# Attention with a row-maximum search on eight cores: the products with V of two steps grouped, and the search given a ring of four banks

### Which function is being tuned?

```python
# L0, for x of 16 x 96 x 1024 tokens, 8 heads of 12 channels, after a group norm
qkv = jnp.einsum('bnc,oc->bno', xt, w_qkv)
attn = jnp.einsum('bhnd,bhmd->bhnm', q, k) * SCALE
attn = jax.nn.softmax(attn, axis=-1)
out = jnp.einsum('bhnm,bhmd->bhnd', attn, v)
out = jnp.einsum('bnc,oc->bno', out, w_proj) + b_proj
# x = x + L0(gn(x)); then x = x + L1(gn(x)), top 2 of 4 experts for each token
```

### What was edited?

The products with V of two steps are issued one behind the other in every second slot (in the last three slots of step work each by itself again), and the probabilities have three buffers in place of two. The search goes round four banks, MISC being the fourth, and each small job of slots 8 to 63 takes one place in that ring, in the order of issue. Within a slot the search product now stands before the score product, and small jobs after slot 63 stand behind the fourth score product in place of the third.

```diff
+PROB_BUFS = 3
+def products_in(slot):
+    a = attended(slot)
+    if not a:
+        return ()
+    if a > ALL - HG:
+        return (a - 1,)
+    return () if a % 2 else (a - 2, a - 1)
...
+SEARCH_RING = (MXB, MXB + 1, MXB + 2, MISC)
+def search_ring():
+    at, _ = misc_jobs(True)
+    order = []
+    for slot in range(UNIT, ALL):
+        for i in range(HG):
+            order.append(("search", searched(slot) + i))
+            if i == 2:
+                order += at.get(slot, ())
+    return order
+RING_ORDER = search_ring()
+RING_PLACE = {user: p for p, user in enumerate(RING_ORDER)}
+def bank_of(*user):
+    return SEARCH_RING[RING_PLACE[user] % len(SEARCH_RING)] if user in RING_PLACE else MISC
...
-        probs = sb("probs", [P, 2, HG, HALF])
+        probs = sb("probs", [P, PROB_BUFS, HG, HALF])
...
+                def left_by(user):
+                    if user[0] == "search":
+                        pe.wait_ge(max_done, user[1] + 1)
+                    else:
+                        pe.wait_ge(misc_out, number[user] + 1)
+                def ring_free(user):
+                    p = RING_PLACE[user]
+                    if p >= len(SEARCH_RING):
+                        left_by(RING_ORDER[p - len(SEARCH_RING)])
+                    elif SEARCH_RING[p] == MISC:
+                        pe.wait_ge(misc_out, number["v", 0, 1] + 1)
+                    else:
+                        pe.wait_ge(max_done, SHARED - RING + p + 1)
                 def turn(*job):
                     wait(pe, misc_out, number[job])
+                    if job in RING_PLACE:
+                        ring_free(job)
+                    elif job == ("max", NUNITS - 1):
+                        left_by(last_in_ring(MISC))
...
-                    if m < SHARED + ROT:
-                        pe.wait_ge(max_done, SHARED - RING + m % ROT + 1)
-                    else:
-                        pe.wait_ge(max_done, m - ROT + 1)
-                    pe.matmul(ps[:, MXB + m % ROT, :], Qs[0:PAIRS, b, half, g, h, qt * P:(qt + 1) * P],
+                    ring_free(("search", m))
+                    pe.matmul(ps[:, bank_of("search", m), :], Qs[0:PAIRS, b, half, g, h, qt * P:(qt + 1) * P],
...
                     for j in range(HG):
+                        if slot < ALL:
+                            score_m(slot, j)
                         if a is not None:
                             score_t(a, j)
-                        if slot < ALL:
-                            score_m(slot, j)
-                        if a and j:
-                            prob_v(a - 1, j)
-                        if j == 2:
+                        if j:
+                            for step in products_in(slot):
+                                prob_v(step, j)
+                        if j == (2 if slot < ALL else HG - 1):
                             do_jobs(slot)
...
-                                wait(act, pv_done, a - 1)
+                                wait(act, pv_done, a - PROB_BUFS + 1)
...
-                            nc.scalar.activation(probs[:, a % 2, j, :], ps[:, SCORE_BANKS[HG * a + j], :], ACT.Exp,
+                            nc.scalar.activation(probs[:, a % PROB_BUFS, j, :], ps[:, SCORE_BANKS[HG * a + j], :], ACT.Exp,
```

More of the change, by code:

```diff
@@ L108, in tile_before @@
     before = [n for n in range(i) if SCORE_BANKS[n] == SCORE_BANKS[i]]
[L109 to L112, removed]
+    return before[-1] if before else None
 def acc_slot(hh):
@@ L179, in misc_jobs, with last_in_ring @@
     return at, {job: n for n, job in enumerate(ordered)}
+SEARCH_RING = (MXB, MXB + 1, MXB + 2, MISC)
[12 more added lines that the diff above has]
+    return SEARCH_RING[RING_PLACE[user] % len(SEARCH_RING)] if user in RING_PLACE else MISC
+def last_in_ring(bank):
+    return [user for p, user in enumerate(RING_ORDER) if SEARCH_RING[p % len(SEARCH_RING)] == bank][-1]
 def wait(eng, sem, value):
@@ L233, in attention_mixture_kernel @@
         q_later = on[1][0:C]
-        raise_by = probs[:].rearrange("p t h n -> p (t h) n")
+        raise_by = probs[:, 0:2].rearrange("p t h n -> p (t h) n")
         MR = HG * QT
@@ L589, in mean @@
                     turn("mean", r)
-                    pe.matmul(ps[0:C, MISC, 0:GRP * HALVES * 6], same[:],
+                    pe.matmul(ps[0:C, bank_of("mean", r), 0:GRP * HALVES * 6], same[:],
                               placed[:, r].rearrange("c t k -> c (t k)"), start=True, stop=True).then_inc(misc_ready, 1)
@@ L641, in v @@
                         kt = i * n + k
-                        mm = pe.matmul(ps[:, MISC, k * C:(k + 1) * C], xn[:, b, kt * P:(kt + 1) * P], wv_sb[:],
+                        mm = pe.matmul(ps[:, bank_of("v", b, i), k * C:(k + 1) * C], xn[:, b, kt * P:(kt + 1) * P], wv_sb[:],
                                        start=True, stop=True)
@@ L660, in max_ @@
                     turn("max", m)
-                    pe.transpose(ps[0:rows, MISC, 0:P], negm[m % 2][:, 0:rows], identity[:]).then_inc(misc_ready, 1)
+                    pe.transpose(ps[0:rows, bank_of("max", m), 0:P], negm[m % 2][:, 0:rows], identity[:]).then_inc(misc_ready, 1)
                 def proj(hh):
@@ L667, in proj @@
                     turn("proj", hh)
-                    pe.matmul(ps[0:C, MISC, :], wp_sb[:], on[hh % HALVES][:],
+                    pe.matmul(ps[0:C, bank_of("proj", hh), :], wp_sb[:], on[hh % HALVES][:],
                               start=True, stop=True).then_inc(misc_ready, 1)
@@ L771, in score_t @@
                     bank = SCORE_BANKS[i]
-                    score, searched = tile_before(i)
+                    score = tile_before(i)
                     if score is not None:
                         pe.wait_ge(exp_done, score + 1)
-                    elif searched is not None:
-                        pe.wait_ge(max_done, searched + 1)
+                    elif i >= LATE:
+                        left_by(last_in_ring(bank))
                     for n in range(QT // tiles):
@@ L807, in prob_v @@
                     several = QT // tiles
-                    todo = {1: (0,), 2: (1,), 3: (2, 3)}[part] if several == QT else (0,) if part == (2 if a < LATE // HG else 3) else ()
+                    todo = {1: (0,), 2: (1,), 3: (2, 3)}[part] if several == QT else (0,) if part == (2 if a < LATE // HG - 1 else 3) else ()
                     if part == 1:
@@ L821, in prob_v @@
                             mm = pe.matmul(ps[VW * j:VW * (j + 1), ACC, tile * P:tile * P + queries],
-                                           V[b][:, kt, HG * g + j, :], probs[:, a % 2, j, n * queries:(n + 1) * queries],
+                                           V[b][:, kt, HG * g + j, :], probs[:, a % PROB_BUFS, j, n * queries:(n + 1) * queries],
                                            start=a % HSTEPS == 0 and n == 0, stop=a % HSTEPS == HSTEPS - 1)
@@ L957, in v @@
                     n = KT // 2
-                    src = ps[:, MISC, 0:n * C].rearrange("p (k h d) -> p k h d", k=n, d=D)
+                    src = ps[:, bank_of("v", b, i), 0:n * C].rearrange("p (k h d) -> p k h d", k=n, d=D)
                     for g in range(UNITS):
@@ L973, in max_ @@
                     wait(act, mparts_ready, PARTS * m)
-                    nc.scalar.copy(mts[0:rows], ps[0:rows, MISC, 0:P]).then_inc(misc_out, 1)
+                    nc.scalar.copy(mts[0:rows], ps[0:rows, bank_of("max", m), 0:P]).then_inc(misc_out, 1)
                 def turn_(b):
@@ L1064, in run_pass @@
                             act.wait_ge(st_ready, HG * a + j + 1)
-                            nc.scalar.activation(probs[:, a % 2, j, :], ps[:, SCORE_BANKS[HG * a + j], :], ACT.Exp,
+                            nc.scalar.activation(probs[:, a % PROB_BUFS, j, :], ps[:, SCORE_BANKS[HG * a + j], :], ACT.Exp,
                                                  scale=SCALE).then_inc(exp_done, 1)
-                        if j == 2:
-                            if a and a % HSTEPS == 0:
-                                copy_acc(a // HSTEPS - 1)
+                        if j == 2 and a and a % HSTEPS == 0:
+                            copy_acc(a // HSTEPS - 1)
+                        if j == (2 if slot < ALL else HG - 1):
                             do_jobs(slot)
@@ L1168, in mean @@
                     left("mean", r)
-                    nc.vector.bn_aggr(mv[:, r], ps[0:C, MISC, 0:GRP * HALVES * 6]).then_inc(misc_out, 1)
+                    nc.vector.bn_aggr(mv[:, r], ps[0:C, bank_of("mean", r), 0:GRP * HALVES * 6]).then_inc(misc_out, 1)
                     dve.wait_ge(misc_out, number["mean", r] + 1)
@@ L1206, in proj @@
                     left("proj", hh)
-                    nc.vector.tensor_tensor(X[:, b, cols], ps[0:C, MISC, :], X[:, b, cols], ALU.add).then_inc(misc_out, 1)
+                    nc.vector.tensor_tensor(X[:, b, cols], ps[0:C, bank_of("proj", hh), :], X[:, b, cols], ALU.add).then_inc(misc_out, 1)
                     dve.wait_ge(misc_out, number["proj", hh] + 1)
```

(2 more changed lines are left out.)

### What did one profiled run look like?

The page is one execution under the profiler, slowest core; times in us unless marked ns, Lnnn a source line. Parts: engine busy times, 40 slices in busy tenths (PEclk is TensorE's granted clock), DMA queues, the critical chain, the costliest instruction groups (busy, mean ns, idle before and its releaser), DMA issues.

```text
span 265.5 us, 3794 instructions; the slowest of 8 cores (263.7 to 265.5 us)
## 1 busy us (share of the span) xinstructions
PE 249.5 (94%) x1308; PEld 87.3 (33%) x1308; DVE 192.2 (72%) x407; ACT 166.5 (63%) x334; POOL 50.6 (19%) x66
## 2 busy tenths in 40 slices
PE   5899289999999999999999999999999999999992
PEld 1344123332334323332232233223224232256451
DVE  3749275989877888879898887989895352637752
ACT  2598124777677786767678776776778767702520
POOL 6180059606700200400020040002003100001100
PEclk9999858999999999999999999999999999999798
DMA  6343653401481261100000010000001000000102
GB/s 158 74 64 76 177 144 95 133 2 57 132 207 54 69 180 27 44 1 2 0 2 5 2 41 0 2 0 3 6 0 43 4 0 0 0 2 0 59 5 68
DMA packets 8795, 12.88 MB, mean 48 GB/s; under 512 B 3696, under 2 KB 5712, under 8 KB 8408
## 3 DMA queue, kind: packets, MB, share of 16 engines
q1 hardware_dynamic: 8336, 12.43, 17.9%
q10 hardware_dynamic: 432, 0.12, 0.3%
HBM read 8.72 MB, written 3.00 MB: 44 GB/s over the span
## 4 chain that ended last, share of the span: by engine, by line
PE 84%; SPq 5%; DMA 4%; DVE 2%; issue 2%; ACT 1%; ACTq 0%; DVEq 0%
PE ps L821 24%; PE ps L779 23%; PE ps L797 19%; PE ps L735 4%; PE ps L885 3%; SPq L386 2%; DMA Ks<-k_first_scratch 2%; PE ps L701 2%; PE ps L654 2%; DMA place<-in_ident 2%; PE ps L712 2%; PE ps L668 1%; SPq L404 1%; PE ps L694 1%; PE ps L642 1%
## 5 line engine op out<-in xcount | busy, mean ns | idle before, releaser
L1348 DVE TENSOR_REDUCE hm<-ps 128x1 f32<-128x512 f32 x224 | 139.6, 683 | 28.7 <-PE ps L797 28.5
L1065 ACT ACTIVATE probs<-ps 128x512 f32<-128x512 f32 x256 | 132.7, 600 | 40.2 <-PE ps L779 40.1
L779 PE MATMUL ps<-Qs,Ks 111*128 111x512 bf16 x256 | 93.8, 381 | 0.4 <-ACT probs L1065 0.4
L797 PE MATMUL ps<-Ks,Qs 108*128 108x512 bf16 x224 | 86.4, 389 | 6.1 <-issue 5.8
L821 PE MATMUL ps<-probs,V 128*32 128x512 f32 x512 | 68.2, 605 | 0.0
L779 PEld LDWEIGHTS ps<-Qs,Ks 111*128 111x128 bf16 x256 | 24.4, 98 | 67.6 <-ACT probs L1065 44.8
L1465 POOL TENSOR_TENSOR mparts<-mts,ones 16x128 bf16<-16x128 f32 x16 | 6.2, 390 | 147.8 <-ACT mts L974 147.1
L797 PEld LDWEIGHTS ps<-Ks,Qs 108*128 108x128 bf16 x224 | 21.9, 98 | 36.0 <-DVE hm L1348 15.9
L821 PEld LDWEIGHTS ps<-probs,V 128*32 128x32 f32 x512 | 10.1, 108 | 24.2 <-ACT probs L1065 22.9
L1198 DVE CUSTOM_DVE_ANT_0 probs<-ps,probs 128x512 f32<-128x512 f32 x16 | 10.2, 688 | 3.8 <-ACT probs L1020 2.3
L1233 DVE TENSOR_SCALAR parts_all<-ps,b_sb 128x512 f32<-128x512 f32 x6 | 4.5, 751 | 9.8 <-PE ps L701 9.8
(11 more groups left out here) (127 smaller groups left out, 182.9 us busy)
## 6 DMA issues: line engine op xcount, KB each, us to landing
Qs<-q_scratch SPq DMA_DIRECT2D x18, 144.0 KB
Ks<-k_scratch SPq DMA_DIRECT2D x6, 288.0 KB
Ks<-k_first_scratch SPq DMA_DIRECT2D x4, 288.0 KB
Qs<-q_first_scratch SPq DMA_DIRECT2D x6, 144.0 KB
q_scratch<-parts_all SPq DMA_DIRECT2D x3, 288.0 KB, 8.1
X<-in_x SPq DMA_DIRECT2D x4, 192.0 KB, 4.1
den<-r_scratch SPq DMA_DIRECT2D x3, 256.0 KB
Ks<-parts_all SPq DMA_DIRECT2D x8, 72.0 KB
```

The source lines that it names most:

```text
L779: mm = pe.matmul(ps[:, bank, n * queries:(n + 1) * queries], Ks[0:ROWS, b, g, j, kt * P:(kt + 1) * P], Qs[0:ROWS, b, half, g, j, tile * P: ...
L797: pe.matmul(ps[:, MXB + m % ROT, :], Qs[0:PAIRS, b, half, g, h, qt * P:(qt + 1) * P], Ks[0:PAIRS, b, g, h, kh * HALF:(kh + 1) * HALF], sta ...
L1065: nc.scalar.activation(probs[:, a % 2, j, :], ps[:, SCORE_BANKS[HG * a + j], :], ACT.Exp, scale=SCALE).then_inc(exp_done, 1)
L1348: nc.vector.tensor_reduce(hm[u % 2][:, h, qt, kh:kh + 1], ps[:, MXB + n % ROT, :], AX.X, ALU.max).then_inc(max_done, 1)
```

### How fast was the old version?

| what | before |
|---|---|
| time, median of 3 | 267.7 us |
| profiled execution, its own time | 267.31 us |
| span of its slowest core | 265.5 us (the others from 263.7) |
| TensorE busy in the span | 249.5 us (94%) |
| VectorE, ScalarE busy | 192.2 us (72%), 166.5 us (63%) |
| mean granted clock of TensorE, slowest core | 0.971 |
| share of the chain that ended last: TensorE, DMA queue, DMA, VectorE | 84%, 5%, 4%, 2% |
| VectorE busy from 140 to 160 us | 17.71 us |

### Did it help?

Faster: a run takes 1.5% less time than it did.

The changed kernel takes 264.8 us (median of 5) against 267.7 us; the ratio is 0.985, with a 95% interval from 0.981 to 0.989, so it is faster by 1.1 to 1.9%. Some executions of any kernel here run in a slower state, so every ratio compares the means of the fast executions alone, 264.2 and 268.2 us in this case, and not the two medians. The later kernels were each compared with the kernel before timed beside them: its median was 268.3 us then, and 269.2 us beside the kernels with two places for each transpose and with half the maxima and one step in every slot. The changed kernel's profiled execution took 264.88 us, with a span of 263.1 us on the slowest core (258.7 to 263.1 us over the eight).

The account below looks back on a forecast made before the run. TensorE was taken to bound the stretch from 60 to 240 us. Grouping 30 pairs of V products gains at most 6.6 us, new waits cost 2.6, sum -4.0 us: 263.7 us, range 260.5 to 268.5.

Parts of the forecast that it names:

- The price of a group of V products: TensorE, each slot: V products cost 1.09 us, a second step right behind about 0.87; 0.22 us saved per pair.
- New waits of TensorE for ScalarE and VectorE: Bursts of eight score and eight search products: 0.1 us of waits in each of 26 pairs beside search, 2.6 us.
- the way to a slower kernel: VectorE's other work or a job's ring place tops the burst: 0.4 us in 26 pairs, 271.5 us; slower by over 0.5%: 0.18.
- the likeliest case: Whole kernel: 6.6 us gained by grouping less 2.6 us of new waits, predicted 263.7 us.
- The fourth bank: Search ring in the burst: with four banks, the eighth search product is as tight as the eighth score product.
- Four pairs behind the end of the search: After the search: four of the 30 pairs, each counted at 0.22 us saved.
- A clock of 2.4 GHz from 60 to 240 us: TensorE from 60 to 240 us: busy nearly all the time at the full 2.4 GHz.

Follow-up runs that it names:

- the other six kernels of the table: Before; against it: one step a slot 0.995, three search banks with pairs 1.028, half maxima with pairs 0.970 or one step 0.990; two places per transpose, not compared.

### Why the time moved as it did, and where the forecast was right and wrong

The kernel became faster by 1.5% (ratio 0.985, 0.981 to 0.989; medians 267.7 and 264.8 us), against a forecast of 263.7 us. The main cause is the one that was forecast: two steps' products with V behind each other need only one switch of TensorE to these narrow products and back. With one step's products in every slot again and all else kept, the kernel took 266.7 us, 0.995 of before, so that the grouping is two thirds of the gain. The rest is a start that the fourth search bank makes shorter, less what moved small jobs cost at the end. That the total came out close is in part luck: the gain at the start was not in the forecast, and it stood against losses that the forecast had too small.

**The price of a group of V products (the eight instructions of one step), 1.09 us alone and 0.87 us behind another, 0.22 us saved for a pair of steps: right.** The chain shows 1.85 + 0.10 us for two steps in place of 2 x 1.09, which saves 0.23. With VectorE's maxima cut to half their columns, so that nothing else binds, the stretch of 24 pairs took 135.94 us grouped and 141.56 us ungrouped: 0.234 us a pair. The Trainium skill, TensorEngine Tiling (Array Packing), section Key Properties, says that changing the tiling mode drains TensorE. The trace agrees that a change costs: the first full product behind V takes 0.32 instead of 0.22 us, and a second group of V adds 1.85 - 0.99 = 0.86 us, not 0.99.

**New waits of TensorE for ScalarE and VectorE of 0.1 us in each of 26 pairs, 2.6 us: the mechanism was right in part, the place wrong, the size too small.** Most pairs without a small job (projection, statistics, transpose) have no wait at all, 5.46 against 5.69 us: the fourth bank is just enough for a burst of eight search products. The waits sit in pairs with a transpose of maxima or group statistics, and in those right behind a projection: with a transpose a pair takes 6.02 us where it took 5.79, behind a projection 6.08 where it took 5.82. Two things can add up at a transpose. VectorE falls behind, since it combines the maxima (0.19 us) in the middle of the burst; and the transpose holds one of the four places, so that for the next searches the ring has in effect three banks. That the place alone costs was shown by giving each transpose a second, empty place: 0.43 us each, with the same work. How the wait splits between the two was not shown. Behind a projection TensorE waits for VectorE's sum into X (0.69 us), which empties the projection's place. Over the 24 pairs beside the search VectorE's pace takes back 5.6 - 2.0 = 3.6 us, where the forecast had 2.4; with half the work per maximum six transposes gave 2.8 us, two pairs behind a projection 0.9 and the one with statistics 0.7. The forecast's sum spread the burst's lag evenly over the pairs and kept VectorE's other work and the job's place only as the way to a slower kernel, at 0.4 us in every pair; both were already at work in the likeliest case, at about that price, but in nine pairs of 24.

**The fourth bank was priced only as what makes the grouping possible. It is that:** with three banks and the grouping the kernel took 275.5 us, 1.028 of before, as TensorE then waits for VectorE in every burst. **But it also gives about 2 us at the start, a term that the sum did not have.** From the first to the second combining of maxima the two kernels with whole maxima and three banks took 31.7 and 32.3 us (medians of eight cores), those with four banks 29.1 to 30.0. TensorE runs there at 1.2 GHz after standing still for 4 to 6 us until its transfers have landed, and with four banks it comes back to 2.4 GHz sooner. Timelines of TensorE on core 0, before and after (start us, us, instructions), show the projection behind the first eight searches at 3.62 and at 1.92 us:

```profile
38.83 3.62 PE L654 MATMUL ps<-xn,wqk_sb 96*96 96x512 f32 x4
```

```profile
40.38 1.92 PE L712 MATMUL ps<-xn,wqk_sb 96*96 96x512 f32 x4
```

The granted clock from 40 to 45 us was 0.50 to 0.80 on the eight cores before and 0.79 to 1.00 after; with three banks and the grouping it was 0.50 to 0.84, with four banks and no grouping 0.58 to 1.00. Taken over the whole stretch between the two combinings, the mean granted clock was 0.79 in both kernels with three banks and 0.83 to 0.88 in those with four and whole maxima (medians of eight cores). That the bank shortens the start is shown; that it does so through the clock is read from these rows and was not tried by itself. The Trainium skill, TensorE: Matmul & The Clock Gate, section What's actually happening, has the half clock as the resting state from which activity releases the engine. The trace agrees: on core 0 before, the granted clock was 0.50 from 32 to 34 us, where TensorE did nothing, and 1.00 from 44 to 46 us, when it had been at work since 34.6 us.

**Four pairs behind the end of the search, 0.9 us saved there: wrong.** That stretch took 30.8 us where it took 30.45, on the six cores whose clock held. The grouping does save there, but less: 30.8 against 31.25 us with one step in every slot (0.6 us when counted from the last search product). What the forecast passed over is that the small jobs of this stretch had moved behind the fourth score product, next to the V products. With one step in every slot the stretch took 31.25 against 30.45 us, and its chain puts those 0.8 us on the jobs: a small f32 product right behind a V group takes 1.03 to 1.06 us where it took 0.86 between score products, which after the 0.10 us that the next score product saves leaves 0.08 for each of seven slots, and the 16 gate products take 1.88 in place of 1.68 us. The chain of waits of the changed kernel has

```profile
215.05 1.06 PE ps L759 x2
216.10 0.86 PE ps L837 x4
216.97 1.10 PE ps L759 x2
```

and the second of these jobs, which stands behind score products, pays as well: its weight load waits for VectorE to read the first out of the one bank that both use. Moving these jobs back to the third score product did not help: the stretch took 31.5 us at best. Of the 0.7 us more, 0.5 are at the gate's products, which then stood so close behind the last transpose that they waited for ScalarE to empty the shared bank.

**A clock of 2.4 GHz from 60 to 240 us, which the sum took over from the kernel before: nearly.** On two of the eight cores of the profiled execution it fell to 1.2 GHz around 206 to 210 us, at a cost of 1.6 us, and one of the two is the slowest core. This is that core (window in us, TensorE's busy time, granted clock, DMA share, GB/s):

```profile
206.00:210.00 4.00, 4.00 (x17) 0.58 0.01 4
```

**Sum, forecast and measured.** Forecast: -6.6 + 2.6 = -4.0 us. By the stages of the traces, in medians of eight cores: start about -2.6 (its cores scatter by 1.5 to 2 us), search beside attention -2.5, attention behind it +0.3, and +1.6 more there on two cores. What lies ahead of the first combining was 0.7 us longer, within the 3 us by which its cores scatter. The timed difference is 264.15 - 268.22 = -4.1 us.

### What carries over to other kernels?

Where an engine that bounds the kernel switches between wide products and narrow ones side by side, price the switch from the chain (here 0.23 us a round trip) and group; but count for the burst that this makes how many banks the reader on the other side needs, and find the slots where something else holds one of them, as the waits will be there and right behind them. A small job is not free because its own product is short: what counts is the place it holds, what it stands behind, and whether the next one shares its bank. And a change to a ring acts on every stage that uses it, so walk through the start and the end too before you sum.

### What was not expected of the hardware?

TensorE's clock fell in the stretch behind the search on two of eight cores of the changed kernel, although the engine was busy all the time by the records, and on seven of eight when the late small jobs were put back to the third score product, at 1.6 or 3.3 us. There TensorE stood still for 0.5 us ahead of the gate's products, but it did so on the core without a drop too. The clock fell during or up to 1.5 us after 16 gate products of only 4 columns each, which together take 1.9 us. In the profiled executions of the other six kernels of the table no core showed it in that stretch. Why the order of a few products should decide it stays open.

A maximum over 512 columns of PSUM is recorded with 0.68 us, yet seven in a row take 4.26 us, 0.60 us each; the pitch, not the recorded length, decides how far VectorE falls behind in a burst.
